# First attention with P left unnormalised, mask and maximum in one VectorE pass, and the output projection summed pair by pair

### What is the reference?

```python
# _L0_attn_ref: H, S, D_MODEL, D_HEAD = 16, 512, 128, 64
q = jnp.einsum('bsd,hde->bhse', Q, WQ)
k = jnp.einsum('btd,hde->bhte', K, WK)
v = jnp.einsum('btd,hde->bhte', V, WV)
scores = jnp.einsum('bhse,bhte->bhst', q, k) * q.shape[-1] ** (-0.5)
scores = jnp.where(jnp.tril(jnp.ones((512, 512), dtype=bool)), scores, -jnp.inf)
wei = jax.nn.softmax(scores, axis=-1)
out = jnp.einsum('bhst,bhte->bhse', wei, v)
return out.transpose(0, 2, 1, 3).reshape(b, s_q, -1) @ WO
...
x = x + ga * _L0_attn_ref(h, K, V, WQ, WK, WV, WO)   # h: modulated layer norm of x
```

### What was edited?

- The score tile no longer gets a mask matmul. One VectorE instruction (`tensor_tensor_reduce`) adds the mask, negates, writes the tile back to PSUM and returns the minimum; ScalarE's exponential takes scale -1.
- P stays unnormalised, and the divisions of P on VectorE and GpSimd go. GpSimd broadcasts the reciprocals to `RB`, TensorE transposes it as a sixth unit of the pair (R), VectorE copies that to `RS`, and multiplies `O` by it on the way to `OT` (`weigh`).
- VectorE copies the units 0, 2, 4 and R, ScalarE 1 and 3. The score ring has three banks in place of four, and the freed bank `YB` takes the output projection, one matmul per pair, and the transposes that end a batch element.
- The steps of all engines are reordered, and VectorE's loop over batch elements is unrolled.
- The rows of the gate `gbB` are broadcast in a short block after the attention, in place of before it.

```diff
...
+        gb0 = sb(ctx, "gb0", [B, D])
+        maskW = sb(ctx, "maskW", [P, S])
...
-        modulation("m0", I["c0"], I["wmod0"], True, [(GB, gbB)])
+        modulation("m0", I["c0"], I["wmod0"], True, [], gb0)
...
+            RS = sb(mem, "RS", [P, 2, S])
+            RB = sb(mem, "RB", [P, 2, NT, P])
...
-            ON_ACT = (1, 3, 4)
-            NU, NA, ND = len(UNITS), len(ON_ACT), len(UNITS) - len(ON_ACT)
-            (s_chain, s_var, s_rstd, s_norm, s_xt, s_h, s_hh, s_hl, s_qp, s_qh, s_ql, s_s, s_mx, s_e, s_rc, s_pn, s_pp, s_t, s_ta, s_td, s_o,
+            R = len(UNITS)
+            ON_ACT = (1, 3)
+            NU, NA, ND = R + 1, len(ON_ACT), R + 1 - len(ON_ACT)
+            EVEN_D, ODD_D, EVEN_A, ODD_A = ((R, 0), (2, "q", 4), ("q", 1), (3,))
...
-            SRING, TBANK, O, MISC = 4, 4, bank[6], bank[7]
-            Y_STEP, X_STEP, XT_STEP = 5, 7, H0 - 3
+            SRING, TBANK, TRING, YB, O, MISC = 3, 3, 2, bank[5], bank[6], bank[7]
+            Y_STEP, ROWS_STEP, X_STEP, XT_STEP = 5, 6, 7, H0 - 5
...
-                return bank[TBANK + (p * NU + u) % 2]
+                return bank[TBANK + u % TRING]
...
-                            ins = nc.vector.reduce_max(nmax[:, h % 2, i:i + 1], bank[(3 * h + k) % SRING][:, c:c + (i + 1) * P],
-                                                       AX, negate=True)
+                            tile = bank[(3 * h + k) % SRING][:, c:c + (i + 1) * P]
+                            ins = nc.vector.tensor_tensor_reduce(out=tile, in0=tile, in1=maskW[:, (NT - 1 - i) * P:S], scale=-1.0,
+                                                                 scalar=-MASKED, op0=ALU.add, op1=ALU.min,
+                                                                 accum_out=nmax[:, h % 2, i:i + 1])
                             if n != 2:
                                 ins.then_inc(s_mx, 1)
                     def divide(b, h):
                         dve.wait_ge(s_e, (b * H0 + h + 1) * 3)
                         nc.vector.reciprocal(rec[:, h % 4, :], rsum[:, h % 4, :]).then_inc(s_rc, 1)
-                        dve.wait_ge(s_rc, b * H0 + h + 1)
-                        for i in (0, 1, 2):
-                            pn = PN[:, h % 4, PCOL[i]:PCOL[i] + (i + 1) * P]
-                            last = nc.vector.tensor_scalar(pn, pn, rec[:, h % 4, i:i + 1], None, ALU.mult)
-                        last.then_inc(s_pn, 1)
+                    def weigh(b, p, first):
+                        dve.wait_ge(s_o, b * NP0 + p + 1)
+                        unit_taken(dve, b, p, R)
+                        if p >= 0 and not first:
+                            dve.wait_ge(s_y, (b - 1) * NP0 + p + 1)
+                        nc.vector.tensor_tensor(OT[:, p % NP0, :], O, RS[:, p % 2, :], ALU.mult).then_inc(s_oc, 1)
...
+                        if not odd and due(p - 3, first):
+                            weigh(b, p - 3, first)
+                        e = ending(b, h, Y_STEP, first)
+                        if e is not None:
+                            nc.vector.tensor_copy(gcol[:, :], modT[:, 4, bass.ds(e, 1)]).then_inc(s_gate, 1)
                         if h < H0:
                             maxima(b, h, first)
-                        if odd and p + 1 < NP0:
-                            queries_low(b, p + 1)
-                        if nxt is not None and h == XT_STEP + 2:
-                            queries_low(nxt, 0)
+                        e = ending(b, h, X_STEP, first)
+                        if e is not None:
+                            dve.wait_ge(s_ax, e + 1)
+                            xb = X[:, bass.ds(e * NT, NT), :]
+                            nc.vector.tensor_tensor(xb, YB.rearrange("p (i d) -> p i d", i=NT), xb, ALU.add).then_inc(s_x, 1)
                         if h <= H0 and not (first and h == 0):
                             divide(b, h - 1)
-                        if due(p - 1, first):
-                            take(b, p - 1, 2 * odd, first)
+                        for u in EVEN_D if not odd else ODD_D:
+                            if u == "q":
+                                if p + 1 < NP0:
+                                    queries_low(b, p + 1)
+                                elif nxt is not None:
+                                    queries_low(nxt, 0)
+                            elif due(p - (2 if u == R else 1), first):
+                                take(b, p - (2 if u == R else 1), u, first)
                         if nxt is not None:
                             if h == XT_STEP - 7:
                                 stats(nxt)
                             if h == XT_STEP - 3:
                                 norm_rows(dve, nxt, s_rstd, s_norm, nxt + 1)
-                            if h == XT_STEP:
+                            if h == XT_STEP + 2:
                                 hidden_low(nxt)
-                        e = ending(b, h, Y_STEP, first)
-                        if e is not None:
-                            nc.vector.tensor_copy(gcol[:, :], modT[:, 4, bass.ds(e, 1)]).then_inc(s_gate, 1)
-                        e = ending(b, h, X_STEP, first)
-                        if e is not None:
-                            dve.wait_ge(s_ax, e + 1)
-                            xb = X[:, bass.ds(e * NT, NT), :]
-                            nc.vector.tensor_tensor(xb, MISC.rearrange("p (i d) -> p i d", i=NT), xb, ALU.add).then_inc(s_x, 1)
-                    run(dve, begin, step)
+                    begin(dve)
+                    for b in range(B):
+                        for h in range(H0 + (AFTER if b == B - 1 else 0)):
+                            step(dve, b, h, b == 0, b + 1 if b < B - 1 else None)
...
+                        pool.memset(maskW[:, :], 0.0).then_inc(s_blank, 1)
+                        pool.wait_ge(s_blank, 1)
+                        pool.affine_select(out=maskW[:, S - P:S], in_=maskW[:, S - P:S], compare_op=ALU.is_ge, fill=MASKED,
+                                           base=0, pattern=[[-1, P]], channel_multiplier=1).then_inc(s_mask, 1)
                         norm_pool(pool, s_var, s_rstd, 1)
...
-                            pn = PN[:, h % 4, PCOL[3]:PCOL[3] + S]
-                            pool.tensor_tensor(pn, pn, rec[:, h % 4, 3:4].broadcast_to([P, S]), ALU.mult).then_inc(s_pp, 1)
+                            if not (first and h < 4):
+                                pool.wait_ge(s_t, (b * NP0 + h // 2 - 1) * NU)
+                            hh = h % 2
+                            wide = rec[:, h % 4, :].unsqueeze(2).broadcast_to([P, NT, HD0])
+                            pool.tensor_tensor(RB[:, (h // 2) % 2, :, hh * HD0:(hh + 1) * HD0], wide, one[:, :].unsqueeze(2).broadcast_to([P, NT, HD0]),
+                                               ALU.mult).then_inc(s_rb, 1)
...
                             ins = act.activation(PN[:, h % 4, pc:pc + (i + 1) * P], bank[(3 * h + k) % SRING][:, c:c + (i + 1) * P],
-                                                 ACT.Exp, bias=nmax[:, h % 2, i:i + 1], accum_out=rsum[:, h % 4, i:i + 1])
+                                                 ACT.Exp, bias=nmax[:, h % 2, i:i + 1], scale=-1.0,
+                                                 accum_out=rsum[:, h % 4, i:i + 1])
...
                     def step(act, b, h, first, nxt):
                         p, odd = divmod(h, 2)
-                        if not odd:
-                            if due(p - 2, first):
-                                take(b, p - 2, 4, first)
-                            if due(p - 3, first):
-                                act.wait_ge(s_o, b * NP0 + p - 2)
-                                if p == 3 and not first:
-                                    act.wait_ge(s_y, b)
-                                act.activation(OT[:, (p - 3) % NP0, :], O, ACT.Copy).then_inc(s_oc, 1)
                         if h < H0:
                             exps(b, h, first)
-                        if due(p - 1, first):
-                            take(b, p - 1, 2 * odd + 1, first)
-                        if not odd and p + 1 < NP0:
-                            queries_high(b, p + 1, first)
+                        for u in EVEN_A if not odd else ODD_A:
+                            if u == "q":
+                                if p + 1 < NP0:
+                                    queries_high(b, p + 1, first)
+                                elif nxt is not None:
+                                    queries_high(nxt, 0, False)
+                            elif due(p - (2 if u == R else 1), first):
+                                take(b, p - (2 if u == R else 1), u, first)
+                        e = ending(b, h, Y_STEP, first)
+                        if e is not None:
+                            act.wait_ge(s_y, (e + 1) * NP0)
+                            act.wait_ge(s_gate, e + 1)
+                            act.activation(AT, YB, ACT.Copy, scale=gcol[:, 0:1]).then_inc(s_at, 1)
```

(192 more changed lines are left out.)

20 lines of the change are left out of this document (7 added, 13 removed).

### Where does the old version spend its time?

One profiled execution on the slowest core, in us unless ns is written; L12 is line 12 of the kernel. 1 busy time (PEld: TensorE's weight loads), 2 busy tenths in 40 slices (PEclk: granted clock), 3 DMA queues, 4 the chain that ended last, 5 costly groups with the idle time before them and its releaser, 6 DMA issues. The chain is left out here.

```text
span 3868.9 us, 78554 instructions
## 1 busy us (share of the span) xinstructions
PE 3222.6 (83%) x24350; PEld 2478.9 (64%) x24352; DVE 2781.0 (72%) x6618; ACT 2136.6 (55%) x5189; POOL 1525.2 (39%) x1776
## 2 busy tenths in 40 slices
PE   6999999999999996499995288888888888548998
PEld 3666666666666664379994167667676777547877
DVE  5999999999989995763334578778777877551444
ACT  3666666666666663125553166666666666322443
POOL 1221212221212211137773266666666666414430
PEclk9999999999999997599997599999999999756999
DMA  3000000000000000201113100000000000021111
GB/s 81 1 1 0 0 0 0 0 0 0 0 0 0 0 1 17 84 20 48 47 46 85 38 2 2 2 2 2 2 2 2 2 2 2 14 80 28 36 40 30
DMA packets 75267, 69.41 MB, mean 18 GB/s; under 512 B 17680, under 2 KB 66960, under 8 KB 74400
## 3 DMA queue, kind: packets, MB, share of 16 engines
q1 hardware_dynamic: 53744, 35.79, 3.1%
q0 software_dynamic: 12832, 26.31, 2.5%
q10 hardware_dynamic: 8448, 4.20, 0.4%
HBM read 44.76 MB, written 21.50 MB: 17 GB/s over the span
## 5 line engine op out<-in xcount | busy, mean ns | idle before, releaser
L483 POOL TENSOR_TENSOR PN<-PN,rec 128x512 f32<-128x512 f32 x256 | 266.7, 1042 | 1130.8 <-DVE rec L425 1130.8
L1500 DVE TENSOR_SCALAR PT<-duo 128x384 int32<-128x384 int32 (+1 forms) x768 | 413.6, 593 | 227.6 <-PE duo L1689 220.8
L510 ACT ACTIVATE PN<-duo,nmax 128x512 f32<-128x512 f32 (+3 forms) x1024 | 527.2, 534 | 15.9 <-DVE nmax L418 13.4
L418 DVE TENSOR_REDUCE nmax<-duo 128x1 f32<-128x512 f32 (+3 forms) x1024 | 429.9, 478 | 86.1 <-PE duo L573 85.0
L429 DVE TENSOR_SCALAR PN<-PN,rec 128x128 f32<-128x128 f32 (+2 forms) x768 | 450.2, 639 | 9.0
L1577 ACT ACTIVATE PT<-PT 128x384 f32<-128x384 f32 (+1 forms) x768 | 374.3, 558 | 144.4 <-DVE PT L1500 144.4
L587 PE MATMUL duo<-ident,PN 128*128 128x128 f32 x2560 | 354.8, 277 | 96.7 <-DVE PT L435 61.5
L571 PE MATMUL duo<-KH,QS 128*128 128x256 f32 (+2 forms) x1024 | 412.8, 403 | 4.1 <-DVE QS L408 4.0
L518 ACT ACTIVATE PT<-duo 128x512 f32<-128x512 f32 x384 | 234.8, 612 | 323.2 <-PE duo L587 323.2
L587 PEld LDWEIGHTS duo<-ident,PN 128*128 128x128 f32 x2560 | 273.8, 141 | 141.7 <-ACT PT L518 55.4
L572 PE MATMUL duo<-KL,QS 128*128 128x256 f32 (+2 forms) x1024 | 330.3, 323 | 0.0
(11 more groups left out here) (370 smaller groups left out, 8069.3 us busy)
## 6 DMA issues: line engine op xcount, KB each, us to landing
rows<-hn_h SPq DMA_DIRECT2D x32, 256.0 KB, 2.3
W<-in_w SPq DMA_DIRECT2D x3, 1792.0 KB, 12.7
X<-in_x SPq DMA_DIRECT2D x16, 256.0 KB, 5.4
yg<-ffn SPq DMA_DIRECT2D x16, 256.0 KB, 3.6
yg<-ffn ACTq DMA_DIRECT2D x16, 256.0 KB, 4.1
Y<-in_w SPq DMA_DIRECT2D x2, 2048.0 KB, 9.8
out<-X SPq DMA_DIRECT2D x16, 256.0 KB, 2.3
hg<-rows,idx POOLq DMA_INDIRECT x136, 2.6
```

What stands on the lines that cost most here:

```text
L418: ins = nc.vector.reduce_max(nmax[:, h % 2, i:i + 1], bank[(3 * h + k) % SRING][:, c:c + (i + 1) * P], AX, negate=True)
L483: pool.tensor_tensor(pn, pn, rec[:, h % 4, 3:4].broadcast_to([P, S]), ALU.mult).then_inc(s_pp, 1)
L510: ins = act.activation(PN[:, h % 4, pc:pc + (i + 1) * P], bank[(3 * h + k) % SRING][:, c:c + (i + 1) * P], ACT.Exp, bias=nmax[:, h % 2, i: ...
L1500: nc.vector.tensor_scalar(PT[:, h % PRING, c:c + w].bitcast(I32), bank[(3 * h + k) % SRING][:, m:m + w].bitcast(I32), 0x7FFFFFFF, None, AL ...
```

### How long did it take before?

| | before |
|---|---|
| median of three runs | 3871.94 us (3869.84 to 3872.69) |
| the profiled execution, its time | 3871.77 us |
| its span | 3868.9 us |
| first and last mask matmul (the attention stage) | 69.7 and 1467.7 us |
| busy, whole span: PE, DVE, ACT, POOL | 3222.6, 2781.0, 2136.6, 1525.2 us |
| granted TensorE clock from 500 to 1000 us | 1.00 |

### What did the forecast say?

TensorE's busy time, 1300 us, was taken as the new attention stage's floor, 1330 with waits, against 1398 before. With part of VectorE's 85 us starving regained and other costs deducted, about 60 us less: 3812 us, range 3765 to 3900.

### Did it help?

The edit saved 4.0% of the run time.

The changed kernel takes 3716.03 us against 3870.89 us, a ratio of 0.960 (95% interval 0.9586 to 0.9611): 155 us less, where the prediction had 60 less and a range down to 3765. Its profiled execution took 3715.29 us, with a span of 3713.6 us. The attention stage, first to last key matmul (`KH`), went from 68.7 to 1467.4 us before, and goes from 68.2 to 1315.9 us after: 1398.7 and 1247.7 us. So 151 of the 155 us are in the stage, 5.46 us per head before and 4.87 after.

What follows compares the result with a forecast made beforehand.

Steps and rivals of the forecast that it cites:

- Who sets the pace: Attention stage: TensorE and VectorE both nearly full; VectorE sets the pace outside the projection bursts, TensorE inside them.
- The mask matmuls: TensorE in attention: loses 1024 mask matmuls, 235.4 us busy but overlapping their neighbours, estimated at 40 to 80 us real time.
- new transposes: TensorE in attention: gains 512 transposes at 0.13 us each, 67 us.
- TensorE's floor: Attention stage: TensorE's busy time stays near 465/500 of the 1398 us stage, so the new stage takes at least 1300 us.
- The allowance of 30 us: Attention stage: some waits remain above TensorE's 1300 us, giving an estimated stage of 1330 us.
- The sum: Whole kernel: after all gains and costs, about 60 us less, 3812 us.
- the gate block: Gate broadcast moved behind the attention stage: costs some 5 us, eating part of the gain.
- VectorE, put at 35 to 135 us less: VectorE in attention: loses 450.2 us of divisions, gains copies (177 us), multiplications of O (88 us) and mask-and-minimum cost.
- The mask-and-minimum: VectorE's new score pass: streams like the old maximum, 478 ns on average, plus an accumulator write, 50 to 150 us in all.
- The burst of projection matmuls: Projection, 7.13 us per batch element, starves VectorE of scores; spreading it returns part of the 85 us of starving.
- The strongest way to the other side: New VectorE instruction streams at half rate, adding about 340 us, ending near 3950 us; slower overall had chance 0.19.

### Why was the prediction right in its direction and wrong in its size?

The main cause of the 155 us: the change takes work from both engines that limited the attention, and the mask matmuls on TensorE cost nothing until VectorE has lost its divisions. With the divisions of P left out of the old kernel it took 3770 us, 102 less; with the mask matmuls left out, 3873, no change; with both, 3678, 193 less. The new kernel lies some 38 us above that. This is a net figure: the transposes of the reciprocals on TensorE (about 67 us), the mask pass and the added copies on VectorE cost time, and summing the projection pair by pair gives time back, 51 us in the new kernel. The other parts of the change were not tried alone: the new order of the steps, the score ring of three banks, and the copies moved from ScalarE to VectorE.

- Who sets the pace, VectorE outside the projection bursts and TensorE inside them: right. Taking only TensorE's mask matmuls out of the old kernel changed nothing; taking the divisions out gave 102 us; putting the divisions back into the new kernel cost 300 us and made it 145 us slower than the old. That nearly all of VectorE's idle time was its wait in the bursts was said too strongly: from 500 to 1000 us it was 32.9 of 43 us.
- The mask matmuls, put at 40 to 80 us, which the 67 us of new transposes were to cancel: this is the step that failed. Put back into the new kernel they cost 95 us, while the transposes cost the 67 us that were forecast (four take 0.52 us). The mask matmuls' busy time of 230 ns each overlaps their neighbours, as said, but the start of a matmul is not all that it costs: a 256-key tile of the new kernel takes 0.37 us with the mask matmul and 0.24 without, since the key matmul behind it (the matmul of queries with keys) delays its successor by 0.20 us, not 0.12. This could have been read beforehand, in the timeline of the kernel before:

```profile
704.71 0.23 PE L573 MATMUL duo<-maskN,identb 128*128 128x128 bf16 x1
704.75 0.36 PE L571 MATMUL duo<-KH,QS 128*128 128x256 f32 x1
704.95 0.28 PE L572 MATMUL duo<-KL,QS 128*128 128x256 f32 x1
705.07 0.23 PE L573 MATMUL duo<-maskN,identb 128*128 128x128 bf16 x1
```

The mask matmul (`L573`) takes 0.04 us from start to start, the key matmul behind it (`L571`) 0.20 us, and the second key matmul (`L572`), with no mask matmul ahead of it, 0.12 us. So a mask matmul with a key matmul behind it costs about 0.12 us. There are three of these in a head, and a fourth costs its own distance of 0.04 to 0.07 us: some 0.4 us per head, about 100 us in all.

- TensorE's floor, its old busy time of 1300 us for the stage: too high by some 30 us, and this failed too. Without divisions the old kernel's stage took 1303 us, which looks like the forecast floor, but that is in part luck: TensorE, with the same work, was busy for only 1268 us of it. What made up the difference, no run shows.
- The allowance of 30 us for waits behind that floor: too large. In the new order TensorE is busy for 1232 us of a stage of 1247.7 us, so it is idle for 16.
- The sum: of the 82 us between the 1330 forecast for the stage and the 1248 measured, some 32 are the floor (1300 against 1268), 28 the mask matmuls (95 against the 67 that were to cancel them) and 14 the allowance. Under 10 are left open. The rest of the miss is the gate block behind the stage, put at some 5 us: what follows the last key matmul took 2397.7 us after and 2401.5 us before, so its cost doesn't show.
- VectorE, put at 35 to 135 us less: its busy time over the whole span fell by 168 us, 2781.0 to 2612.8. The mask-and-minimum was mis-sized upward. Its accumulator read of 0.14 us overlaps the next pass, and the passes themselves are 14 to 52 ns longer than the maxima, so it added 26 us by start distances, or 40 us by busy time, and not 50 to 150. As TensorE was the bound by then, this moved the end little.
- The burst of projection matmuls, in which VectorE starved for score tiles, "Part of the 85 us of starving thus comes back": right. With the new kernel's projection put back into one burst it took 3767 us, 51 more.
- The strongest way to the other side, the mask-and-minimum at half the rate: it did not happen. The 512-element pass takes 693 ns, the maximum over 512 took 679. The 3950 us given for it lie just below what its own terms give: VectorE's 1277 us in the old stage, less 35 to 135, plus 340, end at about 3956 to 4056 us.

### What carries over to other kernels?

Where two engines are both over 90% busy, find what each alone would take, and sum a change for both: here the cut on the hidden engine showed nothing until the other was cut too, and then showed whole (92 us, where the same small matmuls put into the new kernel cost 95). A busy time read while an engine still waits for another is not exactly its floor: here it was some 30 us of 1300 too high. Price a small matmul between others by how far it moves the starts of its neighbours, in the timeline, and not by its busy time or its own start distance. A long run of one kind of work in one engine's order is worth spreading even where that engine is full, if the engine fed by it has little to spare.

### What was not expected of the hardware?

The smallest division is the slowest. VectorE's `tensor_scalar` on 128 columns, the first of its three, takes 1167 ns, the one on 384 columns 408 ns, in the old kernel and in the new one with its divisions back (1166 and 408). Another `tensor_scalar` of 128 columns from SBUF to SBUF, in the norm, takes 334 ns in the same stretch. What differs is that GpSimd starts its division of the same head at the same moment, 0.04 us later in the profile, and takes 1042 ns:

```profile
702.83 1.76 DVE L429 TENSOR_SCALAR PN<-PN,rec 128x128 f32<-128x128 f32 x3
702.87 1.04 POOL L483 TENSOR_TENSOR PN<-PN,rec 128x512 f32<-128x512 f32 x1 [3.15 <-DVE rec L425]
```

In all 256 heads of the old kernel VectorE's first division ends 78 to 85 ns after GpSimd's. The `tensor_scalar` of the norm does the same, in the whole span of the old kernel: in 68 of its 128 executions GpSimd does nothing beside it, and it takes 330 to 346 ns; in the other 60, all in the second layer, it overlaps a GpSimd instruction, takes 495 to 1077 ns, and ends 79 to 86 ns after that instruction. Not every GpSimd instruction does this: one on 4 columns (`rstd` in the norm, about 1.01 us long in the profile) lies beside 30 of the longer divisions, and they keep their usual lengths. So about 0.83 us per head, some 213 of the 450 us that the divisions cost VectorE, are in all likelihood a wait for GpSimd's division. No run took GpSimd's part away alone, so this is read from the trace and not isolated.

The Trainium skill, in SBUF — State Buffer, section "SBUF: two separate sides", says that VectorE and GpSimd share one pair of SBUF ports under an exclusive lock, held for a whole instruction, and that only some forms of VectorE instructions take it. The trace agrees as far as a VectorE instruction ends some 80 ns after the GpSimd instruction beside it; the trace does not name the lock.

The Trainium skill, in TensorE: Matmul & The Clock Gate, section "Step-by-step: what each phase is for", says that weight loads are pulled ahead of matmuls that are still running. The trace agrees: in the new kernel key matmuls with weight loads of 0.19 us each follow each other by 0.12 us, so the loads run beside the matmuls ahead of them. Why a bf16 matmul of 128 columns between them disturbs this by 0.08 us, no run here shows.
